# High feature parts on GpSimd, an earlier first normalisation and two earlier conversions in a two-layer graph kernel

## The chip, the core and the metric

The kernel runs on one core of a Trainium2 chip. TensorE (PE) multiplies, VectorE (DVE), ScalarE (ACT) and GpSimd (POOL) do the elementwise work, and SyncE (SP) issues the transfers. The metric is device time in microseconds (us) of one execution; less is better.

## The reference, cut to what matters

`x` is 4096 x 256, `adj` is 4096 x 4096 of zeros and ones (all fp32), and the weights are 256 x 256.

```python
hidden = x @ W0 + b
x1 = layernorm(x + (adj != 0) @ hidden / deg[:, None])       # deg: column sums of (adj != 0)
mx = x1 @ W1
res = tanh(|mx| / |x1| * artanh(|x1|)) * mx / |mx|           # per row; |.| is the row's length
gamma = max(2 / (1 - |res|^2), 1e-15)
two_mean = adj @ (gamma * res) / clamp(adj @ (gamma - 1))
# a_mean, alpha = row sums of adj, tanh/artanh per row, relu between two maps, then
out = layernorm(x1 + u)
```

Each of the two products with `adj` reads all of it, 64 MB.

## The kernel before, in words

Rows are handled as 32 tiles of 128, four tiles make a quad, and there are eight quads. `adj` is read twice as 64 chunks of 512 x 512. Chunk `n` of the first product (0 to 63) belongs to output block `n // 8` and input quad `n % 8`; the second product has 64 more, called m 0 to 63 here (n = 64 + m). SP loads a chunk to `raw` (3 buffers), ACT writes it in the rounded fp32 form to `ring` (`convert`, L255; 3 buffers), and PE multiplies it with `feats`. `feats` holds each feature row twice, a rounded high part and the low part that is left, so that two matmuls give nearly fp32. In the first product DVE also makes byte marks of each chunk (`mark`, L527) and counts degrees.

Every engine works through an order written out by hand, in program order, with semaphores between engines. The stage that the change touches lies between the two products:

- The last output block of the first product is chunks 56 to 63. Between the four output tiles of each of chunks 56 to 62, PE does the work of one quad of the next layer (`middle`): `transpose_x1` (L452) twice, then `dense1` (L462, `mx = x1 @ W1`) twice. The last quad is worked in m 3.
- DVE adds the low sums of block 6 (`add_low`, L536), takes the row statistics of a quad (`spreads`: L556, L549, L552), asks POOL for the square roots, and writes the normalised rows (`normalised`, L572), for which PE's transposes wait. The loop asks for the statistics of quad q before it normalises quad q - 1.
- ACT copies transposed rows out (`store_x1T`, L273), copies `mx` and takes its squared lengths (`store_mx`, L277 and L281), converts chunks, and computes Ln and tanh when DVE asks (`function`, L238, with a load of the next function's table in some places). It also computed the high part of the second product's features (`high_features`, L295), four tiles a quad: `mx` times a scale per row, rounded.
- DVE turns lengths into scales in five groups (`x1_lengths`, `mx_lengths`, `weigh`; WEIGHTS are groups of 8, 8, 8, 4, 4 tiles), and makes the low parts (`low_features`, L652) from the high ones.
- POOL computes powers when asked (`power`, L200): `spread_roots` and `length`. At the start it makes the low parts of the first product's features (L191).

m 0 needs `ring` of chunk 64, the features of quad 0 and the eighth block's sums taken out of PSUM (`store_high(7)` on ACT, `add_low(7)` on DVE).

Of the kernel before, what the change touches and what calls it, by code (L numbers as in the profile page):

```python
# [7 lines left out]
F = 256  # L8
T = N // P
C = 4  # L10
Q = T // C
W = C * P
CHUNKS = Q * Q
# [13 lines left out]
ALU = mybir.AluOpType  # L27
ACT = mybir.ActivationFunctionType
# [14 lines left out]
def adj_resnorm(nc, x, x_cols, adj_cols, w0, bias, w1, out):  # L43
# [3 lines left out]
    with ExitStack() as ctx:  # L47
        def sb(name, shape, dt=F32):
            return ctx.enter_context(nc.sbuf_tensor(name, shape, dt))

        def sem(name):
            return ctx.enter_context(nc.semaphore(name))

        feats = sb("feats", [P, T, FW], F32R)
# [21 lines left out]
        one = {n: sb(n, [P, T]) for n in (  # L76
            "deg", "inv_deg", "ratio", "mx_ss", "nom_ss", "u_ss", "x_norm", "v1", "v2", "v3", "arg", "fun",
            "mx_square", "mx_norm", "scale", "gamma1", "coef", "inv_den", "alpha", "den", "u_square", "u_norm",
            "variance", "rstd", "warm")}
# [3 lines left out]
        mx = x_again  # L83
# [22 lines left out]
        chunk_done = sem("chunk_done")  # L106
# [8 lines left out]
        scale_ready = sem("scale_ready")  # L115
        hi1_done = sem("hi1_done")
# [59 lines left out]
        @block.gpsimd  # L176
        def _(pool):
            pool.memset(ident[:, :], 0.0).then_inc(const_ready, 1)
            pool.wait_ge(const_ready, 1)
            pool.affine_select(out=ident[:, :], in_=ident[:, :], compare_op=ALU.not_equal, fill=1.0, base=0,  # L180
                               pattern=[[-1, P]], channel_multiplier=1).then_inc(const_ready, 1)
            pool.memset(exponents[:, 0, :], -0.5)
            pool.memset(exponents[:, 1, :], 0.5)
            pool.memset(halves[:, :, :], 0.5)
            pool.memset(one["warm"][:, :], 0.5)
            pool.memset(feats[:, :, 2 * F + 1:2 * F + 2].bitcast(F32), 1.0)
            pool.memset(feats[:, :, 2 * F + 3:FW].bitcast(F32), 0.0).then_inc(const_ready, 1)

            for t in range(T):
                pool.wait_ge(hi_done, t + 1)  # L190
                pool.tensor_tensor(feats[:, t, F:2 * F], hid[:, t % HIDS, :], feats[:, t, 0:F].bitcast(F32),  # L191
                                   ALU.subtract).then_inc(split_done, 1)

            class Asked:
                made = 0

            def power(dst, src, exponent):
                Asked.made += 1
                pool.wait_ge(pow_arg, Asked.made)
                pool.tensor_tensor(dst, src, exponent, ALU.pow).then_inc(pow_done, 1)  # L200

            def spread_roots(q):
                at = slice(C * q, C * (q + 1))
                power(roots[:, :, at], spread[:, :, at], exponents[:, :, at])

            def length(g):
                at = slice(*WEIGHTS[g])
                power(one["mx_norm"][:, at], one["mx_square"][:, at], halves[:, 0, at])

            pool.wait_ge(const_ready, 3)  # L210
            for q in range(Q - 1):
                spread_roots(q)
            length(0)
            length(1)
            length(2)
            spread_roots(Q - 1)
            length(3)
            length(4)
            for g in range(len(SECOND)):
                at = slice(*SECOND[g])  # L220
                power(pair_roots[:, :, at], pair[:, :, at], halves[:, :, at])
                power(one["u_norm"][:, at], one["u_square"][:, at], halves[:, 0, at])
                power(one["rstd"][:, at], one["variance"][:, at], exponents[:, 0, at])

        @block.scalar
        def _(act):
# [8 lines left out]
            def function(at, which, following):  # L235
                Asked.made += 1
                act.wait_ge(act_arg, Asked.made)
                act.activation(one["fun"][:, at], one["arg"][:, at], which).then_inc(act_done, 1)  # L238
                if following is not None:
                    warm(following)  # L240
# [5 lines left out]
            def convert(n):  # L246
                if n < CHUNKS:
                    act.wait_ge(marked, n + 1)
                    src = marks[:, n % BYTES, :, :]
                else:  # L250
                    act.wait_ge(raw_landed[n % RAW], 16 * (n // RAW + 1))
                    src = raw[:, n % RAW, :, :]
                if n >= RING:
                    act.wait_ge(chunk_done, n - RING + 1)
                act.activation(ring[:, n % RING, :, :], src, ACT.Copy).then_inc(ring_ready, 1)  # L255
# [28 lines left out]
            def middle(q, between):  # L284
                if q > 0:
                    store_mx(2 * q - 1)
                store_x1T(2 * q)
                convert(between)
                store_x1T(2 * q + 1)
                store_mx(2 * q)  # L290

            def high_features(q):
                act.wait_ge(chunk_done, CHUNKS - Q + q + 1)
                for t in range(C * q, C * (q + 1)):
                    act.activation(feats[:, t, 0:F], mx[:, t, :], ACT.Identity, scale=one["scale"][:, t:t + 1])\  # L295
                        .then_inc(hi1_done, 1)

            def store_sums(b):
                for c in range(C):
                    t = C * b + c  # L300
                    wait_tile(Q + b, c)
                    act.activation(sums[:, t, :], acc[:, c, 0:G], ACT.Copy).then_inc(sums_stored, 1)
                    act.wait_ge(squares_stored, t)
                    act.activation(junk[:, :], acc[:, c, 0:F], ACT.Square,  # L304
                                   accum_out=one["nom_ss"][:, t:t + 1]).then_inc(squares_stored, 1)
# [23 lines left out]
            middle(4, CHUNKS - 2)  # L329
            function(slice(*WEIGHTS[0]), ACT.Tanh, None)  # L330
            function(slice(*WEIGHTS[1]), ACT.Tanh, None)
            act.wait_ge(scale_ready, 1)
            high_features(0)
            middle(5, CHUNKS - 1)
            act.wait_ge(scale_ready, 2)
            high_features(1)
            high_features(2)
            middle(6, CHUNKS)
            function(slice(*WEIGHTS[2]), ACT.Tanh, None)
            high_features(3)  # L340
            store_mx(2 * 7 - 1)
            convert(CHUNKS + 1)
            store_high(Q - 1)
            act.wait_ge(scale_ready, 3)
            high_features(4)
            convert(CHUNKS + 2)
            high_features(5)
            function(slice(*WEIGHTS[3]), ACT.Tanh, ACT.Ln)
            convert(CHUNKS + 3)
            act.wait_ge(scale_ready, 4)  # L350
            high_features(6)
            function(slice(*LENGTHS[1]), ACT.Ln, ACT.Tanh)
            convert(CHUNKS + 4)
            store_x1T(14)
            store_x1T(15)
            store_mx(14)
            convert(CHUNKS + 5)
            store_mx(15)
            function(slice(*WEIGHTS[4]), ACT.Tanh, ACT.Ln)
            act.wait_ge(scale_ready, 5)  # L360
            high_features(7)
            convert(CHUNKS + 6)
            convert(CHUNKS + 7)

# [127 lines left out]
        def _(dve):  # L492
# [3 lines left out]
            def link(ins):  # L496
                Steps.made += 1
                ins.then_inc(step, 1)
                dve.wait_ge(step, Steps.made)

            class Asked:
                pow, act = 0, 0
# [57 lines left out]
            def spreads(q):  # L560
                at = slice(C * q, C * (q + 1))
                dve.wait_ge(x_landed[q // 2], 16)
                dve.wait_ge(sum_ready, C * (q + 1))
                statistics(range(C * q, C * (q + 1)), residual0)
                dve.tensor_scalar(spread[:, 1, at], moments[:, at, 1], float(F), 1e-38, ALU.mult, ALU.max)
                link(dve.tensor_scalar(spread[:, 0, at], moments[:, at, 1], LN_EPS, None, ALU.add))
                return ask_power()

            def normalised(q, asked):
                dve.wait_ge(pow_done, asked)  # L570
                for t in range(C * q, C * (q + 1)):
                    dve.tensor_scalar(nodes[:, t, :], nodes[:, t, :], moments[:, t, 0:1], roots[:, 0, t:t + 1],  # L572
                                      ALU.subtract, ALU.mult).then_inc(x1_ready, 1)
# [94 lines left out]
            degrees()  # L668
            asked = spreads(0)
            add_low(Q - 2)  # L670
            for q in range(1, Q - 1):
                following = spreads(q)
                normalised(q - 1, asked)
                asked = following
# [14 lines left out]
            asked = spreads(Q - 1)  # L689
# [118 lines left out]
```

## Time and profile before

| | |
|---|---|
| time, median of 3 runs | 600.26 us (599.06 to 600.27) |
| the profiled execution | 598.35 us, span 596.6 us |
| PE busy | 552.9 us, 93% of the span |
| ACT busy | 367.5 us, 62% |
| DVE busy | 333.8 us, 56% |
| POOL busy | 69.7 us, 12% |
| mean granted clock of TensorE | 0.974 of full speed |
| moved by DMA | 148.06 MB, mean 248 GB/s |

The span is from the first to the last instruction; the rest of the profiled execution's time lies around it. Busy shares are averages over the whole span; a stage between the products takes only a sixth of it and has to be read by itself.

### The profile page before, as it was taken

How to read it: one execution, taken by the hardware profiler on the slowest of the kernel's cores; microseconds unless marked ns; L12 is line 12 of the kernel's file. 1: busy time of each engine (PE TensorE's matmuls, PEld its weight loads, DVE VectorE, ACT ScalarE, POOL GpSimd, SP SyncE). 2: the span in 40 equal slices, each digit the busy share in tenths (PEclk: the TensorE clock that was granted, in tenths of full speed). 3: DMA queues.
4: the chain of work that ended last, by engine and by line, in shares of the span. 5: the costliest groups of instructions: out<-in, count | busy, mean ns of one | idle time of the engine just before them, and what ended most of it. 6: DMA issues, size and time to landing. Idle time of an engine off the chain costs nothing.

```text
span 596.6 us, 9212 instructions
## 1 busy us (share of the span) xinstructions
PE 552.9 (93%) x3392; PEld 496.7 (83%) x3392; DVE 333.8 (56%) x1246; ACT 367.5 (62%) x526; POOL 69.7 (12%) x72
## 2 busy tenths in 40 slices
PE   6899999999999999699998889999999999999930
PEld 5778888888888888588778889999999999999930
DVE  3798985777785858898448320054204430346444
ACT  1655555555555555567896876578647865696731
POOL 2570000000000000232212000011101110112011
PEclk9999999999999999999999889999999999999975
DMA  8969895959894949200014468767876787768710
GB/s 299 418 246 410 331 407 232 419 222 406 302 419 169 415 153 410 76 0 1 2 70 142 161 241 305 276 224 296 299 272 257 276 293 283 277 241 315 273 55 36
DMA packets 22558, 148.06 MB, mean 248 GB/s; under 512 B 2416, under 2 KB 3056, under 8 KB 6128
## 3 DMA queue, kind: packets, MB, share of 16 engines
q1 hardware_dynamic: 22512, 147.47, 65.0%
q8 instruction: 27, 0.44, 0.3%
q14 instruction: 19, 0.16, 0.1%
HBM read 143.26 MB, written 4.19 MB: 247 GB/s over the span
## 4 chain that ended last, share of the span: by engine, by line
PE 81%; ACT 6%; DVE 5%; DMA 4%; issue 2%; POOL 1%; SPq 0%; POOLq 0%; DVEq 0%; ACTq 0%
PE banks L412 38%; PE banks L436 19%; PE banks L438 19%; DMA raw<-in_adj_cols_dram 4%; PE banks L462 3%; ACT ring L255 2%; ACT feats L295 1%; PE banks L396 1%; PE banks L452 1%; ACT junk L281 1%; ACT wide L277 1%; DVE marks L527 1%; DVE nodes L556 1%; DVE feats L652 1%; DVE stats L549 0%
## 5 line engine op out<-in xcount | busy, mean ns | idle before, releaser
L436 PE MATMUL banks<-feats,ring 128*128 128x260 f32 x1024 | 247.8, 286 | 5.6 <-ACT ring L255 4.4
L412 PE MATMUL banks<-feats,ring 128*128 128x512 f32 x1024 | 246.7, 399 | 0.1
L438 PE MATMUL banks<-feats,ring 128*128 128x256 f32 x1024 | 246.7, 283 | 0.0
L412 PEld LDWEIGHTS banks<-feats,ring 128*128 128x128 f32 x1024 | 192.0, 189 | 43.5 <-issue 0.4
L436 PEld LDWEIGHTS banks<-feats,ring 128*128 128x128 f32 x1024 | 194.8, 190 | 6.5 <-ACT ring L255 6.4
L438 PEld LDWEIGHTS banks<-feats,ring 128*128 128x128 f32 x1024 | 194.9, 190 | 0.1
L255 ACT ACTIVATE ring<-marks 128x2048 fp32r<-128x2048 uint8 x64 | 122.5, 1915 | 90.3 <-PE banks L412 86.0
L527 DVE TENSOR_SCALAR_CACHE_REDUCE marks<-raw 128x512 uint8<-128x512 f32 x256 | 158.7, 681 | 20.2 <-DMA raw<-in_adj_cols_dram 19.8
L255 ACT ACTIVATE ring<-raw 128x2048 fp32r<-128x2048 f32 x64 | 121.4, 1910 | 50.9 <-PE banks L438 50.9
L711 DVE COPY alpha<-wide 128x8 f32<-128x8 f32 (+1 forms) x5 | 0.8, 169 | 102.4 <-ACT junk L304 102.4
L200 POOL TENSOR_TENSOR roots<-spread,exponents 128x8 f32<-128x8 f32 x8 | 13.1, 1638 | 236.0 <-DVEq L506 236.0
L396 PE MATMUL banks<-w_sb,wide 128*128 128x256 f32 x128 | 30.2, 397 | 7.5 <-DMA wide<-in_x_cols_dram 5.3
L396 PEld LDWEIGHTS banks<-w_sb,wide 128*128 128x128 f32 x128 | 25.2, 199 | 12.1 <-issue 8.2
L536 DVE TENSOR_TENSOR nodes<-banks,nodes 128x256 f32<-128x256 f32 x32 | 12.6, 422 | 33.4 <-ACT nodes L267 33.4
L200 POOL TENSOR_TENSOR pair_roots<-pair,halves 128x16 f32<-128x16 f32 (+1 forms) x5 | 12.0, 2394 | 127.2 <-DVEq L506 127.2
L191 POOL TENSOR_TENSOR feats<-nodes,feats 128x256 fp32r<-128x256 f32 x32 | 22.4, 730 | 19.5 <-ACT feats L244 19.5
L549 DVE BATCH_NORM_STATS2 stats<-nodes 128x6 f32<-128x256 f32 x64 | 22.2, 413 | 0.5
L527 DVE DVE_READ_ACCUMULATOR marks<-raw 128x1 f32 x256 | 21.1, 82 | 0.0
L238 ACT ACTIVATE fun<-arg 128x8 f32<-128x8 f32 (+2 forms) x17 | 3.4, 201 | 27.4 <-DVEq L511 27.4
L233 ACT ACT_TABLE_LOAD x14 | 18.0, 1283 | 0.3
L462 PE MATMUL banks<-w_sb,x1T_sb 128*128 128x256 f32 x64 | 15.4, 384 | 2.0 <-ACT x1T_sb L273 1.9
L518 DVE TENSOR_TENSOR nodes<-banks,bias_sb 128x256 f32<-128x256 f32 x32 | 11.5, 416 | 9.4 <-DMA bias_sb<-in_bias_dram 8.4
(104 smaller groups left out, 345.6 us busy)
## 6 DMA issues: line engine op xcount, KB each, us to landing
raw<-in_adj_cols_dram SPq DMA_DIRECT2D x128, 1024.0 KB, 5.2
wide<-in_x_cols_dram SPq DMA_DIRECT2D x8, 512.0 KB, 13.8
wide<-in_x_dram SPq DMA_DIRECT2D x4, 1024.0 KB, 8.3
out_dram<-nodes SPq DMA_DIRECT2D x8, 512.0 KB, 7.9
w_sb<-in_w_dram SPq DMA_DIRECT2D x2, 256.0 KB, 4.0
bias_sb<-in_bias_dram SPq DMA_DIRECT2D x1, 128.0 KB, 6.6
```

Of the source, the lines that this page charges most:

```text
L191: pool.tensor_tensor(feats[:, t, F:2 * F], hid[:, t % HIDS, :], feats[:, t, 0:F].bitcast(F32), ALU.subtract).then_inc(split_done, 1)
L200: pool.tensor_tensor(dst, src, exponent, ALU.pow).then_inc(pow_done, 1)
L233: act.activation(one["warm"][:, 1:2], one["warm"][:, 0:1], which).then_inc(warmed, 1)
L255: act.activation(ring[:, n % RING, :, :], src, ACT.Copy).then_inc(ring_ready, 1)
L396: last = pe.matmul(banks[:, t % BANKS, 0:F], xT[:, q, k, c * P:(c + 1) * P], w0_sb[:, k, :], start=(k == 0), stop=(k == KT - 1))
L412: last = pe.matmul(acc[:, i, :], ring[:, n % RING, c, i * P:(i + 1) * P], feats[:, C * q + c, 0:2 * F], start=(q == 0 and c == 0), stop=(q ...
L436: pe.matmul(acc[:, i, 0:G], columns, feats[:, t, F:FW], start=(t == 0), stop=False)
L438: last = pe.matmul(acc[:, i, 0:F], columns, feats[:, t, 0:F], start=False, stop=(t == T - 1))
L462: last = pe.matmul(p_dense[:, u % 2, h * F:(h + 1) * F], x1T[u % 2][:, h * F + k * P:h * F + (k + 1) * P], w1_sb[:, k, :], start=(k == 0), ...
L527: last = dve.tensor_scalar(marks[:, n % BYTES, c, :], raw[:, n % RAW, c, :], 0.0, None, ALU.not_equal, ALU.add, accum_out=deg_parts[:, C * ...
L536: dve.tensor_tensor(nodes[:, t, :], acc[:, c, F:2 * F], nodes[:, t, :], ALU.add)\
L549: last = dve.bn_stats(stats[:, t, :], nodes[:, t, :])
```

## The change

ACT no longer computes the high parts; POOL does, as `tensor_scalar` with a scale per row, in a `high_features` of its own placed among its powers. DVE normalises the first quad directly after it has asked for that quad's roots and added block 6, ahead of the statistics of the second quad. On ACT the conversion of chunk 67 moves ahead of the fourth group's tanh and that of chunk 68 moves ahead of the second Ln (`convert(CHUNKS + 3)` and `convert(CHUNKS + 4)`, the latter now directly behind the tanh).

```diff
+            def high_features(q, weights):                      # on POOL
+                pool.wait_ge(scale_ready, weights)
+                pool.wait_ge(chunk_done, CHUNKS - Q + q + 1)
+                for t in range(C * q, C * (q + 1)):
+                    pool.tensor_scalar(feats[:, t, 0:F], mx[:, t, :], one["scale"][:, t:t + 1], None, ALU.mult)\
+                        .then_inc(hi1_done, 1)
             length(0)
             length(1)
+            high_features(0, 1)
+            high_features(1, 1)
+            high_features(2, 2)
             length(2)
+            high_features(3, 2)
+            high_features(4, 3)
             spread_roots(Q - 1)
             length(3)
+            high_features(5, 3)
+            high_features(6, 4)
             length(4)
+            high_features(7, 5)
...
-            def high_features(q):                               # on ACT
-                act.wait_ge(chunk_done, CHUNKS - Q + q + 1)
-                for t in range(C * q, C * (q + 1)):
-                    act.activation(feats[:, t, 0:F], mx[:, t, :], ACT.Identity, scale=one["scale"][:, t:t + 1])\
-                        .then_inc(hi1_done, 1)
...
             function(slice(*WEIGHTS[1]), ACT.Tanh, None)
-            act.wait_ge(scale_ready, 1)
-            high_features(0)
             middle(5, CHUNKS - 1)
-            act.wait_ge(scale_ready, 2)
-            high_features(1)
-            high_features(2)
             middle(6, CHUNKS)
             function(slice(*WEIGHTS[2]), ACT.Tanh, None)
-            high_features(3)
             store_mx(2 * 7 - 1)
             convert(CHUNKS + 1)
             store_high(Q - 1)
-            act.wait_ge(scale_ready, 3)
-            high_features(4)
             convert(CHUNKS + 2)
-            high_features(5)
+            convert(CHUNKS + 3)
             function(slice(*WEIGHTS[3]), ACT.Tanh, ACT.Ln)
-            convert(CHUNKS + 3)
-            act.wait_ge(scale_ready, 4)
-            high_features(6)
+            convert(CHUNKS + 4)
             function(slice(*LENGTHS[1]), ACT.Ln, ACT.Tanh)
-            convert(CHUNKS + 4)
...
             function(slice(*WEIGHTS[4]), ACT.Tanh, ACT.Ln)
-            act.wait_ge(scale_ready, 5)
-            high_features(7)
             convert(CHUNKS + 6)
             convert(CHUNKS + 7)
...
             add_low(Q - 2)
-            for q in range(1, Q - 1):
+            normalised(0, asked)
+            asked = spreads(1)
+            for q in range(2, Q - 1):
                 following = spreads(q)
                 normalised(q - 1, asked)
                 asked = following
```

## Rows read from the trace of the kernel before

**Rows 1.** Waits, 244 to 356 us: engine, line, releaser; total us, times, longest.

```profile
PE banks L452 <- DVE nodes L572: 4.6, 1, 4.6
...
PE banks L436 <- ACT ring L255: 4.4, 2, 2.4
...
PE banks L462 <- ACT x1T_sb L273: 1.9, 2, 1.3
```

**Rows 2.** Windows: length; busy PE, PEld, DVE, ACT, POOL; granted clock; DMA share; GB/s.

```profile
246.50:251.10 4.60, 0.01 (x1) 0.01 (x1) 4.35 (x17) 0.99 (x2) 0.81 (x1) 0.99 0.00 0
251.10:255.42 4.32, 4.32 (x17) 3.66 (x18) 4.19 (x16) 2.99 (x3) 0.83 (x1) 0.62 0.01 4
260.72:268.77 8.05, 8.05 (x42) 6.82 (x41) 7.73 (x26) 5.86 (x14) 3.27 (x2) 1.00 0.00 0
...
329.70:339.50 9.80, 9.75 (x56) 9.15 (x56) 3.52 (x17) 8.11 (x16) 0.00 (x0) 0.84 0.58 217
349.50:353.40 3.90, 3.90 (x20) 3.90 (x21) 0.00 (x0) 3.53 (x2) 0.00 (x0) 0.56 0.66 244
```

**Rows 3.** Timeline of PE: start, us, line, operation, count, idle before and its releaser.

```profile
287.57 1.89 PE L462 MATMUL banks<-w_sb,x1T_sb 128*128 128x256 f32 x8
...
297.05 1.99 PE L462 MATMUL banks<-w_sb,x1T_sb 128*128 128x256 f32 x8 [1.28 <-ACT x1T_sb L273]
...
315.60 0.36 PE L436 MATMUL banks<-feats,ring 128*128 128x260 f32 x1 [1.23 <-DVE nodes L536]
...
335.20 1.99 PE L462 MATMUL banks<-w_sb,x1T_sb 128*128 128x256 f32 x8
...
349.49 0.39 PE L436 MATMUL banks<-feats,ring 128*128 128x260 f32 x1 [1.98 <-ACT ring L255]
```

**Rows 4.** Timeline of DVE, same columns.

```profile
246.36 1.66 DVE L556 SCALAR_TENSOR_TENSOR nodes<-nodes,inv_deg,wide 128x256 f32<-128x256 f32 x4
...
250.30 1.38 DVE L572 TENSOR_SCALAR nodes<-nodes,moments,roots 128x256 f32<-128x256 f32 x4
...
255.55 1.38 DVE L572 TENSOR_SCALAR nodes<-nodes,moments,roots 128x256 f32<-128x256 f32 x4
...
280.78 0.19 DVE L583 TENSOR_TENSOR arg<-v 128x28 f32<-128x28 f32 x1
...
292.64 0.16 DVE L641 TENSOR_TENSOR scale<-v 128x8 f32<-128x8 f32 x1
...
324.31 1.66 DVE L652 SCALAR_TENSOR_TENSOR feats<-wide,scale,feats 128x256 fp32r<-128x256 f32 x4
...
329.36 0.16 DVE L583 TENSOR_TENSOR arg<-v 128x4 f32<-128x4 f32 x1
```

**Rows 5.** Timeline of ACT, same columns.

```profile
282.97 0.22 ACT L238 ACTIVATE fun<-arg 128x28 f32<-128x28 f32 x1
...
286.10 0.59 ACT L273 ACTIVATE x1T_sb<-banks 128x512 f32<-128x512 f32 x1
...
296.40 0.59 ACT L273 ACTIVATE x1T_sb<-banks 128x512 f32<-128x512 f32 x1
...
326.14 0.20 ACT L238 ACTIVATE fun<-arg 128x4 f32<-128x4 f32 x1 [5.35 <-DVEq L511]
...
327.76 1.89 ACT L255 ACTIVATE ring<-raw 128x2048 fp32r<-128x2048 f32 x1
...
345.93 1.71 ACT L295 ACTIVATE feats<-wide,scale 128x256 fp32r<-128x256 f32 x4 [0.35 <-DVEq L642]
```

**Rows 6.** Timeline of POOL, same columns.

```profile
1.18 0.29 POOL L180 TENSOR_SCALAR_AFFINE_SELECT ident<-ident 128x128 f32<-128x128 f32 x1 [0.24 <-POOL ident L178]
...
10.67 2.79 POOL L191 TENSOR_TENSOR feats<-nodes,feats 128x256 fp32r<-128x256 f32 x4 [8.78 <-ACT feats L244]
...
322.09 1.41 POOL L200 TENSOR_TENSOR mx_norm<-mx_square,halves 128x4 f32<-128x4 f32 x1
...
342.56 1.01 POOL L200 TENSOR_TENSOR mx_norm<-mx_square,halves 128x4 f32<-128x4 f32 x1 [19.06 <-DVEq L506]
```

## The prediction, on record before the change was run

> **What bounds the kernel now.** The page gives PE 93% of the span, an average that hides one stage. I read the waits between the products first. PE waits there six times: 4.6 us for the first normalised rows, 2.4 and 2.0 us for conversions, 1.3 and 0.6 us for transposed rows that ACT copies out (together 1.9) and once 1.2 us for block 7's sums [rows 1, 3]. The same view of the whole span lists no wait of PE after 349.5, so from there PE sets the pace and the loads keep up: whatever m 6 starts earlier, the end comes earlier.
>
> Second I read windows, for the clock. After the waits of 4.6, 2.4 and 2.0 us the granted clock averages 0.62, 0.84 and 0.56 over 4.32, 9.80 and 3.90 us, a mix of the 2.4 and the 1.2 GHz level; that loses 0.38 x 4.32 = 1.6, 0.16 x 9.80 = 1.6 and 0.44 x 3.90 = 1.7 us [rows 2]. After the wait of 1.28 us the eight matmuls take 1.99 us, hardly more than the 1.89 us of the undisturbed ones at 287.57, so a short wait costs only itself [rows 3]. Waits (12.1) and lost clock (4.9) make 17 us, which is the most that this change can reach.
>
> Third I read the timelines of DVE, ACT and POOL for what ends each wait. All of it is summed below as "how much earlier than before", place by place; a gain at one place is carried on only as far as the next engine lets it.
>
> **Place 1, the first quad.** The first rows wait behind the second quad's statistics: those start at 246.36 and the normalisation at 250.30; PE starts its transposes 0.8 us after it [rows 2, 4]. Moved ahead, the normalisation can start at 246.36, since its roots were asked for long before, and PE's 4.6 us fall to about 0.7, with no loss of clock. That would be 5.5 us, but PE then reaches the second quad's transposes at 255.2, and these rows are no earlier: DVE does the same work by then in another order, and the second normalisation still starts at 255.55 [rows 4]. PE starts at 255.55 + 0.8 = 256.3 instead of 260.7 (where the third window of the rows starts) [rows 2]. **Gain 4.4 us.** Later quads follow: PE takes 8.05 us a quad [rows 2], DVE 5.2 (250.30 to 255.55) [rows 4].
>
> **Place 2, the first Ln.** A gain that ACT's order takes back. ACT reaches the Ln of all 28 lengths at 282.97 [rows 5], paced by PE; 4.4 us earlier is 278.6. But DVE's argument, whose time is not moved, starts at 280.78 [rows 4] and ACT sees it 0.26 us later, at 281.04. ACT is thus only 1.9 us earlier, and its copy of transposed rows moves from 286.10 to 284.17 [rows 5]. PE starts 0.65 us after such a copy starts (296.40 against 297.05) [rows 3, 5], at 284.82 instead of 287.57 [rows 3]; it is ready at 283.2 and waits 1.6 us. **Gain 2.75 us here.** I take the wait as one without loss of clock, being nearer to 1.28 than to 1.98.
>
> **Place 3, high parts 0 to 3 off ACT.** Four high parts take ACT 1.6 us (the profile's 1.71 us less overlap) [rows 5]. ACT runs 2.6 us earlier at the first tanh, because PE and ACT are 2.75 and 1.9 early and ACT waits there for PE; without quad 0's high parts, the copy at 296.40 comes at 296.4 - 2.6 - 1.6 = 292.2 and frees PE at 292.87, just when PE gets there. The gain at 297.05 is 4.2 us. Quads 1 and 2 (3.2 us) leave too, so the next wait of this kind (0.6 us) goes; quad 3 leaves the path to the copies of block 7's sums. From 297.05 to 315.60 PE has 16.4 us of its own work (18.55 less waits of 0.6 and 1.23 and about 0.3 to refill after them), so m 0 could start at 309.3; I leave 0.5 of the 1.23 us for those copies. **Gain at m 0 5.8 us: 315.60 becomes 309.8** [rows 3].
>
> What hides this work on POOL: quad 0's scale is written at 292.64 before [rows 4], and 2.6 us earlier after; POOL starts at 290.4. The third length is asked for at about 299.4, when ACT has copied that group's `mx`. Twelve rows fit if one takes no more than 0.75 us. If they don't, the third tanh's argument comes late, but ACT reaches that tanh only at 304.3, so another 3 us are covered.
>
> **The price of a row on POOL** is not in the trace: no `tensor_scalar` by a scale per row runs there. Below is the one-input select of half the width, 0.29 us; above is the two-input subtraction of the same width and the same rounded output, 2.79 us for four, so 0.70 a row [rows 6]. I take 0.5, half way, and keep both ends.
>
> **Place 4, conversions and the fourth tanh.** The conversion of chunk 67 now needs only m 0's end and is done by 315.4; PE's 2.4 us and 1.6 us of lost clock before m 3 go. But ACT then waits for DVE's fourth argument, as it did for 5.35 us [rows 5]. DVE's chain to it (sums, statistics, normalisation, low parts of quads 4 and 5) starts from m 0's sums, 5.8 us earlier, so the tanh moves from 326.14 to 320.3 [rows 5] if quad 5's high parts are there. POOL can start them after the roots and the fourth length, near 317.7 (before, that length ended at 323.5) [rows 6]; four rows of 0.5 end at 319.7, and DVE's low parts would end at 320.1 (324.31 + 1.66 - 5.8) [rows 4]: just in time. One wait I add: next to DVE's low-part rows the POOL power of four columns took 1.41 us and alone 1.01 [rows 6], so POOL lost 0.4 us, about one low-part row (1.66 for four) [rows 4]. With it the tanh is at 320.7. Tanh, table and settling take 1.62 us (326.14 to 327.76), conversion 68 1.8 [rows 5], so ACT is at the Ln at 324.1; the Ln's argument is asked for by then (329.36 - 5.8 + 0.26 = 323.8, plus the same 0.4) [rows 4]. 1.62 more, then a copy, 0.65 to PE: 326.5 instead of 335.20 [rows 3]. PE in m 3 gets there at 325.05, and waits about 1.4 us. **Gain 8.7 us.** The low parts' other waits for POOL, on quads 4, 6 and 7, have slack of several us.
>
> **Place 5, the last tanh.** The order from here to the last tanh moves with PE's two dense steps, 8.7 us. ACT was ready for quad 7's high parts at 345.93 - 0.35 = 345.58, and began the conversion for m 6 1.96 us after that; these 1.96 us go [rows 5]. So 349.49 - 8.7 - 1.96 = 338.8 [rows 3], when PE is at 338.5: the wait shrinks from 2.0 to 0.3, and the 1.7 us of clock are not lost. **Gain 10.7 + 1.7 = 12.4 us**, of which nothing can be lost later but for loads. These start from `ring`'s conversions and have 3.8 us for one; the DMA share of 0.58 and 0.66 in the last two windows leaves room [rows 2].
>
> **Sum.** 4.4 - 1.65 + 3.05 + 2.9 + 3.7 = 12.4. The profiled execution's 598.35 (span 596.6 and 1.75 around it) becomes 585.95; the median of the runs lies 1.9 above that execution, so 600.26 - 12.4 = 587.9.
>
> **Rivals.**
> 1. *The clock falls at a wait of about 1.5 us* (place 2 or 4). It would lose 1.7 us, as after 1.98 us [rows 2]: 589.6. Between 1.28 and 1.98 us the trace has nothing.
> 2. *POOL and DVE get in each other's way.* Each high-part row waits for a low-part row and the reverse: quad 5 then comes 1.1 us late, the Ln's chain on DVE beside quad 6's rows 1 more. PE's wait in m 3 becomes 3 to 3.5 us, the clock falls after it (1.6), and after the slow dense steps m 6 is late again (1.7 not won): 12.4 - 1.7 - 1.6 - 1.7 = 7.4 gained, or 593; if only POOL waits, 590. For it speaks the 0.4 us above; against it, that the same two DVE rows show no loss beside POOL's power (1.66 us). The Trainium skill, page "SBUF — State Buffer", section "Who interferes with whom", says that a DVE instruction with two SBUF inputs contends with a GpSimd instruction that reads SBUF, and that whichever issues second is blocked until the first ends. By that rule the time is the 593 of this rival; the longer power in the rows agrees with it for POOL, and no row shows DVE blocked.
> 3. *The other side: a row on POOL costs far more than the subtraction.* From 0.75 us a row the third length is late, from about 1.0 the third tanh and the low parts of quad 3, which stand ahead of block 7's sums on DVE. At 1.5 us, 290.4 + 12 x 1.5 + 1.6 + 6 = 316 for quad 3, the sums and m 0 are no earlier than before, and quad 5 then delays the fourth tanh by what the rest gains; that is the point from which it decides. At 1.6 us m 0 starts at 318.6, 3 later than before: 603. Against it: twice the price of a two-input row.
> 4. *The gains are given back*, because ACT waits for the same DVE answers at the same times: 600. Against it: only the first Ln's time is fixed; every later answer depends on PE or on ACT's freed time.
>
> **Chances.** Forecast 0.42; rival 1 0.18; rival 2 0.28 (a row of 0.7 to 1.4 us on POOL counted in it, with 590 to 599); rival 3 0.07; rival 4 0.05. Within 0.2% (1.2 us), about what a measurement can tell, lies most of rival 4 and a little of 2 and 3: 0.05; slower 0.05; faster 0.90. The range: 2 us below the forecast, for a row of 0.29 us and waits shorter than worked out, up to 595.5, past the 593 of rival 2: 585.5 to 595.5, with some 0.2 outside.
>
> **What would show it.** PE's wait at 246.5 under 1 us and a new one near 255; ACT waiting about 2.4 us for DVE at the first Ln; no wait before m 3, one of 1 to 2 us within it; POOL rows of 0.3 to 0.7 us, start to start; m 6 some 11 us earlier at full clock. The prediction is wrong if POOL rows take over 0.75 us, if low parts (0.4 us a row) get longer beside them, or if the clock falls after the waits in places 2 and 4.

## The result and the profile after

The changed kernel takes 590.5 us in the median of four runs (589.5 to 592.54), against 599.66 us of the kernel before: a ratio of 0.9866 with a 95% interval of 0.9843 to 0.9888, so 8.0 us less (6.7 to 9.4); the two medians differ by 9.2. The forecast was 587.9 us, with a range from 585.5 to 595.5. The profiled spans differ by 596.6 - 588.2 = 8.4 us.

PE's waits between the products, as its timeline after shows them (start, us, line, operation, and the idle time before with its releaser):

```profile
247.54 0.66 PE L448 MATMUL banks<-ident,nodes 128*128 128x128 f32 x4 [0.66 <-DVE nodes L568]
...
256.80 0.66 PE L448 MATMUL banks<-ident,nodes 128*128 128x128 f32 x4 [1.02 <-DVE nodes L568]
...
285.31 1.99 PE L458 MATMUL banks<-w_sb,x1T_sb 128*128 128x256 f32 x8 [1.46 <-ACT x1T_sb L288]
...
310.71 0.36 PE L432 MATMUL banks<-feats,ring 128*128 128x260 f32 x1 [0.92 <-DVE nodes L532]
...
328.97 3.27 PE L458 MATMUL banks<-w_sb,x1T_sb 128*128 128x256 f32 x8 [2.83 <-ACT x1T_sb L288]
```

Five waits with 6.9 us in all stand in place of the 12.1 us before [rows 1, 3]. The waits before m 3 and m 6 are gone. Four of the five are where the forecast put them and within some 0.4 us as long (0.7, 1.1, 1.6, 0.5). The last is not: 2.83 us where 1.4 were forecast. What follows it is in the windows of that stretch (columns: length; busy time of PE, PEld, DVE, ACT, POOL; granted clock; DMA share; GB/s):

```profile
326.20:328.97 2.77, 0.00 (x0) 0.00 (x0) 2.28 (x12) 2.60 (x6) 2.66 (x3) 1.00 0.43 118
328.97:333.36 4.39, 4.39 (x16) 3.80 (x17) 2.11 (x8) 1.49 (x4) 0.00 (x0) 0.61 0.42 172
333.36:342.60 9.24, 9.24 (x73) 9.03 (x72) 3.00 (x16) 7.37 (x14) 2.55 (x3) 1.00 0.31 113
```

PE is idle for 2.8 us, then runs for 4.39 us at a granted clock of 0.61, between its levels of 1.2 and 2.4 GHz, which loses another 0.39 x 4.39 = 1.7 us. At m 6 PE now works without a wait. Before, it lost 2.0 us and 1.7 us of clock there [rows 2, 3].

What held up PE in m 3 is read back over three engines. First ACT's timeline: the first Ln, the conversion of chunk 67, the fourth tanh, the second Ln, and the copy of transposed rows for which PE waits:

```profile
281.52 0.23 ACT L253 ACTIVATE fun<-arg 128x28 f32<-128x28 f32 x1 [2.32 <-DVEq L507]
...
314.85 1.92 ACT L270 ACTIVATE ring<-raw 128x2048 fp32r<-128x2048 f32 x1 [2.43 <-PE banks L434]
323.04 0.21 ACT L253 ACTIVATE fun<-arg 128x4 f32<-128x4 f32 x1 [6.28 <-DVEq L507]
...
326.71 0.21 ACT L253 ACTIVATE fun<-arg 128x4 f32<-128x4 f32 x1
...
328.34 0.58 ACT L288 ACTIVATE x1T_sb<-banks 128x512 f32<-128x512 f32 x1
```

The tanh waits 6.28 us for DVE. DVE's timeline, with quad 5's low parts and the tanh's argument behind them:

```profile
319.68 0.69 DVE L648 SCALAR_TENSOR_TENSOR feats<-wide,scale,feats 128x256 fp32r<-128x256 f32 x1
320.59 0.69 DVE L648 SCALAR_TENSOR_TENSOR feats<-wide,scale,feats 128x256 fp32r<-128x256 f32 x1 [0.21 <-POOL feats L214]
321.49 0.69 DVE L648 SCALAR_TENSOR_TENSOR feats<-wide,scale,feats 128x256 fp32r<-128x256 f32 x1 [0.21 <-POOL feats L214]
322.39 0.48 DVE L648 SCALAR_TENSOR_TENSOR feats<-wide,scale,feats 128x256 fp32r<-128x256 f32 x1 [0.21 <-POOL feats L214]
322.80 0.15 DVE L623 TENSOR_TENSOR arg<-mx_norm,ratio 128x4 f32<-128x4 f32 x1
```

Each row starts 0.90 us after the one before and waits for POOL. POOL's own timeline, rows 0 to 11, 12 to 15, 16 to 19, the fourth length, and quad 5's rows:

```profile
290.90 11.62 POOL L214 TENSOR_SCALAR feats<-wide,scale 128x256 fp32r<-128x256 f32 x12 [3.33 <-DVEq L638]
...
304.15 3.63 POOL L214 TENSOR_SCALAR feats<-wide,scale 128x256 fp32r<-128x256 f32 x4
307.98 4.23 POOL L214 TENSOR_SCALAR feats<-wide,scale 128x256 fp32r<-128x256 f32 x4 [0.20 <-DVEq L638]
...
317.25 1.38 POOL L200 TENSOR_TENSOR mx_norm<-mx_square,halves 128x4 f32<-128x4 f32 x1
318.41 3.95 POOL L214 TENSOR_SCALAR feats<-wide,scale 128x256 fp32r<-128x256 f32 x4
```

A row takes 3.63 / 4 = 0.91 us, and 4.23 / 4 = 1.06 us beside DVE's low parts of quad 3 and the sums behind them; 0.5 was forecast and 0.70 was its upper bound [rows 6]. The twelve rows ahead of the third length end at 302.5, so that this length and the third tanh's argument are late:

```profile
304.19 0.45 DVE L623 TENSOR_TENSOR arg<-mx_norm,ratio 128x8 f32<-128x8 f32 x1 [1.15 <-POOL mx_norm L200]
```

The argument is there at 304.64 and ACT gets to that tanh at 304.96, so of the 3 us of cover at most 0.3 were left. Quad 5 had no such cover.

**Theory:** the price of a row on POOL was mis-sized, and through quad 5's rows, DVE's low parts behind them and the fourth tanh behind these, it costs PE 1.4 us more in m 3 and the clock after it. **Rivals:** the price is made by DVE's use of the same memory; or the wait in m 3 comes from ACT's own queue of table loads and conversions, whenever the tanh starts; or one part of the change carries all of it.

### The profile page after: what moved, and what is told of

The parts are those of the page before. It is cut to its first block, busy times and chain, and to the rows that moved or that the text cites. A ratio compares the mean times of both kernels' runs of the same rounds, so it can differ in the third digit from the quotient of the medians.

```text
span 588.2 us, 9215 instructions
## 1 busy us (share of the span) xinstructions
PE 550.2 (94%) x3392; PEld 493.6 (84%) x3392; DVE 340.6 (58%) x1246; ACT 355.7 (60%) x494; POOL 100.3 (17%) x104
## 4 chain that ended last, share of the span: by engine, by line
PE 77%; DVE 10%; POOL 4%; DMA 4%; issue 3%; ACT 1%; SPq 0%; POOLq 0%; DVEq 0%; ACTq 0%
PE banks L408 35%; PE banks L432 20%; PE banks L434 19%; DMA raw<-in_adj_cols_dram 4%; POOL feats L214 2%; DVE nodes L552 2%; DVE stats L545 2%; DVE nodes L568 1%; PE banks L392 1%; POOL mx_norm L200 1%; PE banks L458 1%; DVE marks L523 1%; DVE moments L548 0%; DVE feats L648 0%; ACT junk L320 0%
## 5 line engine op out<-in xcount | busy, mean ns | idle before, releaser
L214 POOL TENSOR_SCALAR feats<-wide,scale 128x256 fp32r<-128x256 f32 x32 | 30.8, 977 | 8.8 <-DVEq L638 8.8
L458 PE MATMUL banks<-w_sb,x1T_sb 128*128 128x256 f32 x64 | 16.6, 406 | 4.3 <-ACT x1T_sb L288 4.3
L458 PEld LDWEIGHTS banks<-w_sb,x1T_sb 128*128 128x128 f32 x64 | 12.6, 200 | 7.1 <-ACT x1T_sb L288 5.1
```

The lines of the kernel that those rows point to most:

```text
L214: pool.tensor_scalar(feats[:, t, 0:F], mx[:, t, :], one["scale"][:, t:t + 1], None, ALU.mult)\
L458: last = pe.matmul(p_dense[:, u % 2, h * F:(h + 1) * F], x1T[u % 2][:, h * F + k * P:h * F + (k + 1) * P], w1_sb[:, k, :], start=(k == 0), ...
```

## The experiments

Each ratio is to the kernel before on the same chip. Line numbers are those of each kernel.

**One part alone: the first quad.**

```diff
             add_low(Q - 2)
-            for q in range(1, Q - 1):
+            normalised(0, asked)
+            asked = spreads(1)
+            for q in range(2, Q - 1):
```

> Only the first quad's normalisation is moved; the high parts stay on ScalarE and the conversions where they were. Theory (the gain is taken back at the first Ln): PE's wait for the first rows falls from 4.6 to about 0.7 us, the second quad's transposes come about 4 us earlier, then ScalarE waits about 2.4 us for the first Ln and everything after it is 2 to 2.7 us earlier: some 2.3 us gained in all. Rival (the first quad carries the change): 4 us or more stay to the end.

Measured: 594.84 us, ratio 0.9945 (0.9925 to 0.9964), 3.3 us less. PE's timeline at the second quad's transposes, at the dense steps of the fifth and sixth quad, and at m 6:

```profile
256.45 0.66 PE L452 MATMUL banks<-ident,nodes 128*128 128x128 f32 x4 [1.02 <-DVE nodes L572]
...
284.95 1.99 PE L462 MATMUL banks<-w_sb,x1T_sb 128*128 128x256 f32 x8 [1.44 <-ACT x1T_sb L273]
294.64 1.99 PE L462 MATMUL banks<-w_sb,x1T_sb 128*128 128x256 f32 x8 [1.37 <-ACT x1T_sb L273]
...
347.10 0.39 PE L436 MATMUL banks<-feats,ring 128*128 128x260 f32 x1 [1.98 <-ACT ring L255]
```

and ACT's at the first Ln:

```profile
281.17 0.23 ACT L238 ACTIVATE fun<-arg 128x28 f32<-128x28 f32 x1 [2.31 <-DVEq L511]
```

The second quad starts at 256.45 where it was 260.7, 4.3 us earlier; ACT waits 2.31 us at the Ln, and at 294.64 (297.05 before) and 347.10 (349.49) 2.4 us are left [rows 3]. This is the loss at the first Ln that place 2 forecast. The times alone, 2.2 to 4.5 us less by the interval, would leave room for the rival; the trace does not.

**One part alone: the high parts on POOL** (the part of the diff on POOL, with ACT's lines of high parts removed and its conversions left in their order).

> Only the high parts move to GpSimd; the first quad and the conversions stand as before. Theory (a GpSimd row takes 0.92 us, not the 0.5 that was forecast, and quad 5's rows hold up the fourth tanh): quads 0 to 3 are hidden, m 0 comes about 3 us earlier, but the fourth tanh only about 1 us earlier, the conversion of chunk 67 behind it makes PE wait about 4 us before m 3, and some 3 to 5 us are gained at m 6. Rival (the high parts off ScalarE are worth what was forecast for a row of 0.5 us): 6 to 7 us.

Measured: 595.24 us, ratio 0.9953 (0.9938 to 0.9968), 2.8 us less (1.9 to 3.7), just under the theory's 3 to 5 and far from the rival's 6 to 7. PE's timeline at m 0 and m 3:

```profile
313.40 0.36 PE L432 MATMUL banks<-feats,ring 128*128 128x260 f32 x1 [0.87 <-DVE nodes L532]
...
329.29 0.59 PE L432 MATMUL banks<-feats,ring 128*128 128x260 f32 x1 [4.21 <-ACT ring L270]
```

and ACT's at the fourth tanh:

```profile
325.72 0.21 ACT L253 ACTIVATE fun<-arg 128x4 f32<-128x4 f32 x1 [10.56 <-DVEq L507]
```

m 0 is 2.2 us earlier than before (315.60), but the tanh only 0.4 (326.14), and m 3 behind it only 0.4 [rows 3, 5]. ACT has 10.6 us of idle time ahead of this tanh: the time taken off ACT is not what was short there. What is gained comes at m 6, where quad 7's high parts no longer stand ahead of the conversion; in the view of the waits (engine, line, releaser; total us, times, longest) PE has only the one at m 3 for a conversion, where two stood before [rows 1]:

```profile
PE banks L432 <- ACT ring L270: 4.2, 1, 4.2
```

**One part alone: the two conversions.**

```diff
             high_features(5)
+            convert(CHUNKS + 3)
             function(slice(*WEIGHTS[3]), ACT.Tanh, ACT.Ln)
-            convert(CHUNKS + 3)
+            convert(CHUNKS + 4)
             act.wait_ge(scale_ready, 4)
             high_features(6)
             function(slice(*LENGTHS[1]), ACT.Ln, ACT.Tanh)
-            convert(CHUNKS + 4)
```

> Only the two conversions move: chunk 67's ahead of the fourth tanh, chunk 68's directly behind it and ahead of quad 6's high parts and the second Ln. Theory: PE's 2.4 us before m 3 go, but ScalarE's second copy of transposed rows is only about 1.8 us earlier, so that PE waits some 2.3 us inside m 3 and the clock falls there in place of before m 3; the clock at m 6 is won, 2 to 3.5 us in all. Rival (the wait only changes its place): nothing.

Measured: 596.72 us, ratio 0.9965 (0.9945 to 0.9985), 2.1 us less. PE's timeline in m 3 and at m 6:

```profile
332.63 3.58 PE L462 MATMUL banks<-w_sb,x1T_sb 128*128 128x256 f32 x8 [2.38 <-ACT x1T_sb L273]
...
348.51 0.39 PE L436 MATMUL banks<-feats,ring 128*128 128x260 f32 x1 [1.89 <-ACT ring L255]
```

The wait moved from before m 3 into it, with the clock lost there (eight matmuls in 3.58 us), as expected; that m 6 would win its clock back was wrong in this execution, for the wait of 1.89 us is still there and the granted clock is 0.68 over the 3.89 us after it. The ten executions of this kernel differ more than its gain: four took 593.5 to 595.2 us at a mean granted clock of 0.979, six 596.2 to 598.2 us at 0.973 to 0.976, and the trace is of one of the six. The three parts multiply to 0.9945 x 0.9953 x 0.9965 = 0.9864, the ratio of the whole change: no part carries it alone, and as far as ratios known to 0.002 each can tell, none spoils another.

**The price of a row by itself.** Ahead of the changed kernel's work, on tiles not yet in use (ScalarE waits for all of it; an extract with comments for the reader, in which `scaled` is one `tensor_scalar` a row):

```diff
+            scaled(nodes[:, 2, 0:1], feats[:, T - 6:T, 0:F])     # per row, rounded fp32 out
+            scaled(nodes[:, 2, 0:1], nodes[:, 4:10, :])          # per row, fp32 out
+            scaled(0.5, nodes[:, 10:16, :])                      # a constant
+            for t in range(16, 22):
+                pool.tensor_tensor(nodes[:, t, :], nodes[:, 0, :], nodes[:, 2, :], ALU.mult).then_inc(tried, 1)
+            pool.wait_ge(tried, 25)                              # DVE starts 12 rows of its own here
+            scaled(nodes[:, 2, 0:1], feats[:, T - 18:T - 6, 0:F])
```

> The changed kernel with a trial ahead of its work: on GpSimd, while VectorE is idle, six rows of 256 scaled by a value per row into rounded fp32, six into plain fp32, six scaled by a constant, six two-input multiplications; then twelve scaled rows while VectorE does twelve two-input rows. ScalarE waits for all of it, so the whole run is some 25 us longer and its time means nothing. Theory (the price is the operation's own): 0.9 us start to start alone, the same with a constant or nearly, 0.7 for the two-input row, and not over 1.1 beside VectorE. Rival (VectorE's use of the same memory makes the price): 0.5 alone and 0.9 beside it. In both, VectorE's rows, 0.40 alone, get longer beside GpSimd if the two share a port.

POOL's timeline of the trial, from one profiled execution (the rows into fp32 in two views, by a value per row and by a constant):

```profile
2.62 5.43 POOL L196 TENSOR_SCALAR feats<-nodes 128x256 fp32r<-128x256 f32 x6
8.03 5.42 POOL L196 TENSOR_SCALAR nodes<-nodes 128x256 f32<-128x256 f32 x6
...
13.41 4.92 POOL L196 TENSOR_SCALAR nodes<-nodes 128x256 f32<-128x256 f32 x6
18.30 4.12 POOL L202 TENSOR_TENSOR nodes<-nodes 128x256 f32<-128x256 f32 x6
22.53 11.65 POOL L196 TENSOR_SCALAR feats<-nodes 128x256 fp32r<-128x256 f32 x12
```

and DVE's twelve rows beside the last of these groups:

```profile
22.46 6.15 DVE L675 SCALAR_TENSOR_TENSOR feats<-nodes 128x256 fp32r<-128x256 f32 x12 [22.46 <-POOL nodes L202]
```

Alone, a row scaled by a value per row takes 5.43 / 6 = 0.91 us into rounded fp32 and 5.42 / 6 = 0.90 into fp32, so the rounding costs next to nothing; by a constant it takes 4.92 / 6 = 0.82; the two-input row takes 4.12 / 6 = 0.69. The price is the operation's own, and the first rival falls. The two do get in each other's way, but little: DVE's rows take 6.15 / 12 = 0.51 us each, where four took 1.66 before [rows 4] (from the second on, 0.69 or 0.70 and 0.47 us in turn), and POOL's twelve rows take 11.65 us instead of 12 x 0.91 = 10.9, so the six or seven of them that ran beside DVE lost some 0.1 us each.

**The wait for quad 5 taken out: the fourth tanh first.**

```diff
-            low_features(5)
             weigh(3, m3)
             logarithm = x1_lengths(1)
+            low_features(5)
             low_features(6)
```

> The changed kernel with one more edit: on VectorE the fourth group's weights and the second Ln's argument stand ahead of the low parts of quad 5, which wait for GpSimd's rows. Theory (quad 5's rows on GpSimd hold up the fourth tanh, and with it PE in m 3): the tanh moves from 323.0 to about 319.5, PE's 2.8 us in m 3 shrink to under 0.5, the clock does not fall there, and m 6 comes about 4 us earlier than in the changed kernel: 12 us against before. Rival (the table loads and conversions between the two functions, or the load of chunks, set m 3 and m 6): within 1 us of the changed kernel, 8 against before.

Measured: 584.43 us, ratio 0.9769 (0.9746 to 0.9793), 13.8 us less than before. POOL and its prices are as in the changed kernel. ACT's timeline at the tanh and the Ln:

```profile
318.22 0.21 ACT L253 ACTIVATE fun<-arg 128x4 f32<-128x4 f32 x1 [2.71 <-DVEq L507]
...
322.54 0.20 ACT L253 ACTIVATE fun<-arg 128x4 f32<-128x4 f32 x1 [0.80 <-DVEq L507]
```

and PE's at the dense step that waited 2.83 us:

```profile
324.80 1.99 PE L458 MATMUL banks<-w_sb,x1T_sb 128*128 128x256 f32 x8
```

PE has no wait in m 3 and keeps its clock. 13.8 us is more than the 12 expected, but some 0.9 of it lies ahead of the stage: in this trace DVE ends block 6's sums and goes on at 245.51, and before at 246.36 [rows 4], with the same program up to there. The edit also puts DVE's own work on quad 5's low parts (1.66 us where it doesn't wait) behind the tanh's argument, so it doesn't weigh POOL's rows alone; the next run does. ACT's queue between tanh and copy is the same and doesn't matter: the second rival falls. Of all the kernels tried, this has the lowest time and the lowest ratio.

**The same wait shortened from the other side: quads 4 and 5 back on ACT**, and the changed kernel again beside it.

```diff
...
             convert(CHUNKS + 2)
+            act.wait_ge(scale_ready, 3)
+            act_features(4)
+            act_features(5)
             convert(CHUNKS + 3)
...
```

In the lines not shown POOL no longer makes these two quads' rows, and DVE's low parts of them wait for ACT.

> The changed kernel with the high parts of quads 4 and 5 alone back on ScalarE, ahead of the conversion of chunk 67, where it waits for VectorE anyway. Theory: quad 5's low parts no longer wait for GpSimd, the fourth tanh comes about 1.5 us earlier than in the changed kernel, PE's wait in m 3 falls to about 1.4 us and the clock does not fall there: about 3 us less than the changed kernel, 11 less than before. Rival (ScalarE's time is what counts, so work on it delays the conversions): slower than the changed kernel by up to 3.2 us.

> The changed kernel itself, for a comparison on one chip with the two others: 8 to 9 us less than before, as in its first runs.

Measured: 585.81 us, ratio 0.9797 (0.9778 to 0.9816); the changed kernel on the same chip 590.64 us, 0.9861 (0.9821 to 0.9901). With quads 4 and 5 on ACT, ACT's timeline at the tanh:

```profile
320.14 0.21 ACT L252 ACTIVATE fun<-arg 128x4 f32<-128x4 f32 x1 [3.55 <-DVEq L515]
```

and PE's at m 0 and at the dense step:

```profile
309.59 0.36 PE L440 MATMUL banks<-feats,ring 128*128 128x260 f32 x1 [0.59 <-DVE nodes L540]
...
326.07 1.99 PE L466 MATMUL banks<-w_sb,x1T_sb 128*128 128x256 f32 x8 [1.04 <-ACT x1T_sb L287]
```

The wait falls from 2.83 to 1.04 us with no clock lost, and 3.2 us more work on ACT make the kernel 4.8 us faster than the changed one, where 3 were expected: they fill time in which ACT waited for DVE. The tanh comes 320.14 - 309.59 = 10.55 us after m 0, as it did before the change (326.14 - 315.60 = 10.54) [rows 3, 5], against 12.3 in the changed kernel: POOL's rows of quad 5 cost it 1.8 us.

**Cheaper rows on POOL**, by the two-input form:

```diff
-                    pool.tensor_scalar(feats[:, t, 0:F], mx[:, t, :], one["scale"][:, t:t + 1], None, ALU.mult)
+                    pool.tensor_tensor(feats[:, t, 0:F], mx[:, t, :], one["scale"][:, t:t + 1].broadcast_to((P, F)), ALU.mult)
```

> The changed kernel with each high-part row on GpSimd made by a two-input multiplication, the scale broadcast along the row, in place of the scaling by a value per row. Theory (the price of a GpSimd row sets the fourth tanh): a row takes 0.70 us in place of 0.92, quad 5's four rows end 0.9 us earlier, and so do the fourth tanh and PE in m 3, whose wait of 2.8 us shrinks to about 1.9; 0.9 us less than the changed kernel, or 2.5 less if the clock no longer falls there. Rival (the rows' price doesn't set it): no difference to the changed kernel.

Measured: 591.42 us, ratio 0.9896 (0.9860 to 0.9932), not to be told from the changed kernel's 590.64 beside it. By its letter the rival wins, but its reason is not what the trace shows. POOL's timeline, rows of quads 5 and 6:

```profile
317.47 2.49 POOL L214 TENSOR_TENSOR feats<-wide,scale 128x256 fp32r<-128x256 f32 x4
323.85 2.32 POOL L214 TENSOR_TENSOR feats<-wide,scale 128x256 fp32r<-128x256 f32 x4 [3.89 <-DVEq L638]
```

DVE's, at the operations ahead of the second Ln:

```profile
323.86 0.62 DVE L598 TENSOR_TENSOR x_norm<-roots 128x4 f32<-128x4 f32 x1
...
325.10 0.53 DVE L575 TENSOR_SCALAR v<-x_norm 128x4 f32<-128x4 f32 x1
```

and PE's at the dense step:

```profile
329.02 2.85 PE L458 MATMUL banks<-w_sb,x1T_sb 128*128 128x256 f32 x8 [3.78 <-ACT x1T_sb L288]
```

Quad 5 is done in 2.49 instead of 3.95 us. But DVE's operations on four columns, some 0.16 us each where POOL is idle (329.36 in [rows 4]), take 0.53 to 0.62 us beside POOL's two-input rows of quad 6, one after the other in the chain to the second Ln, and PE waits 3.78 us, with a granted clock of 0.61 over the 4.38 us after it.

**The same, with quad 6's rows held back** until DVE has that chain behind it:

```diff
             logarithm = x1_lengths(1)
+            dve.sem_inc(second_asked, 1)
...
+            pool.wait_ge(second_asked, 1)
             high_features(6, 4)
```

> The kernel with two-input rows on GpSimd, and one wait more: quad 6's rows start only when VectorE has asked for the second Ln and made its series. Theory (VectorE's small operations, 0.2 us alone, take up to 0.6 us beside two-input rows on GpSimd, and that gave back what the cheaper rows won): the second Ln comes about 1.5 us earlier than with two-input rows alone, PE's wait in m 3 falls from 3.8 to about 2.3 us, and the time is 1 to 2 us less. Rival (something else, such as the conversion of chunk 68, sets the second Ln): no difference.

Measured: 589.54 us, ratio 0.9835 (0.9820 to 0.9850). DVE's timeline at one of the same operations:

```profile
325.19 0.17 DVE L577 TENSOR_SCALAR v<-x_norm 128x4 f32<-128x4 f32 x1
```

and PE's at the dense step:

```profile
328.39 1.99 PE L460 MATMUL banks<-w_sb,x1T_sb 128*128 128x256 f32 x8 [2.23 <-ACT x1T_sb L290]
```

The operation is back at 0.17 us and the wait shrinks by 1.55 us, as the theory had it; the time shrinks by more than the 1 to 2 us expected (0.9896 to 0.9835), for the clock no longer falls. So with two-input rows DVE's loss beside them took the gain. What the cheaper rows win by themselves is little: the fourth tanh comes 322.66 - 310.73 = 11.9 us after m 0, 0.4 less than in the changed kernel, not the 0.9 expected, because beside quad 5's rows DVE's last normalisation takes 1.97 in place of 1.46 us and the two small operations behind it 0.58 and 0.54. The changed kernel with quad 6's rows held back was not run. The interval of this run lies below that of the kernel with cheaper rows alone (0.9860 to 0.9932), but overlaps that of the changed kernel, from which the time does not tell it apart.

**A last edit to the fastest kernel: block 7's sums ahead of quad 3's low parts.**

```diff
+            add_low(Q - 1)
             low_features(3)
-            add_low(Q - 1)
```

> The kernel with the fourth group's weights ahead of quad 5's low parts, and block 7's sums on VectorE ahead of quad 3's low parts. Theory (these low parts, lengthened beside GpSimd, are what holds up the sums): PE's 0.9 us before m 0 fall to about 0.5, so 0.4 us less than without this edit, hardly to be told apart. Rival (ScalarE's copies of the sums set m 0): no difference, and a little more where quad 3's low parts come late.

Measured: 586.74 us, ratio 0.9795 (0.9779 to 0.9811), against 0.9769 (0.9746 to 0.9793) without the edit: a miss, if anything slower. PE's timeline at m 0 and in m 3:

```profile
309.76 0.36 PE L432 MATMUL banks<-feats,ring 128*128 128x260 f32 x1 [0.59 <-DVE nodes L532]
...
326.75 1.99 PE L458 MATMUL banks<-w_sb,x1T_sb 128*128 128x256 f32 x8 [1.57 <-ACT x1T_sb L288]
```

The wait before m 0 falls from 0.9 to 0.59 us as expected, but the low parts now stand in DVE's chain to the fourth tanh, and a new wait of 1.57 us appears in m 3, 1.3 us net by the two waits; the intervals of the two kernels overlap. The expectation had looked at m 0 alone.

## Why the prediction was right, and what was off

The time lies in the range, but 2.6 us above the forecast, whose sum was for rows of 0.5 us. What happened is a case to which the prediction gave 0.28: rows of 0.7 to 1.4 us, counted in rival 2, with 590 to 599. All three of its signs of being wrong came: POOL's rows take over 0.75 us, quad 5's low parts get longer beside them (0.69 us, and 0.48 for the last, which has no row beside it), and the clock falls after the wait in place 4 (in place 2 it does not). The number fits because the range was made wide for the rivals, not because the forecast's own working was right there.

- **Place 1 held**: 0.66 us where 0.7 was forecast, and the second quad held back to 256.80 (256.3 forecast; the profiled execution after reaches its first normalisation 0.4 us later than the one before did, so the two agree within 0.1).
- **Place 2 held**: ACT waits 2.32 us for the first Ln's argument (2.4 forecast), PE 1.46 us (1.6), with no loss of clock. Alone, the first quad keeps 2.4 of its 4.3 us in the trace.
- **Place 3 held in its result**: m 0 at 310.71, which is 309.8 plus the 0.4 us above and 0.5 more. The wait there is 0.92 us where 0.5 was left for ACT's copies. With block 7's sums ahead of quad 3's low parts it is 0.59, so about 0.3 us of it came by these low parts, behind the late third length. What hides POOL's first rows was right, but the cover was nearly used up: the rows are 0.9 us, above the 0.75 us from which the forecast let the third length come late.
- **Place 4 failed in one term: "I take 0.5, half way".** A row costs 0.91 us by itself. "Four rows of 0.5 end at 319.7" became 318.4 + 3.95 = 322.4, and "just in time" became 1.4 us late: the tanh comes 323.04 - 310.71 = 12.3 us after m 0 and not 320.7 - 309.8 = 10.9. The wait in m 3 grows by the same, from 1.4 to 2.83 us, and the clock falls after it. The chain of waits was right: with quads 4 and 5 back on ACT the tanh is at 10.55 and the wait is 1.04 us, and with quad 5's low parts behind the tanh's argument there is none.
- **Place 5 held**: no wait and no lost clock at m 6.
- **The sum**: 12.4 less 1.4 in m 3 and 1.7 of clock is 9.3, less about 0.9 by which the stage is late at m 0 is 8.4, the difference of the spans.
- **The bounds** on the unseen price were the real mistake. The two-input row of 0.70 us was taken as the most that a one-input row can cost; the range nevertheless held the time, because rival 2 carried rows of 0.7 to 1.4 us.
- **Rival 2's mechanism** is there, but small in the changed kernel. DVE's four low parts of quad 5 wait for POOL because of the rows' own price (3.63 of quad 5's 3.95 us, by quad 3's rows); the 0.2 us that DVE loses on three of them isn't what makes them late, for after each it still waits 0.21 us for POOL. The rule of the Trainium skill ("SBUF — State Buffer", section "Who interferes with whom") that the second to issue is blocked until the first ends goes too far for these rows: in the trial DVE's rows beside POOL's grew by 0.1 us on average, not by the 0.9 us of a POOL row. Beside two-input rows the traces come nearer to it: there DVE's small operations last 0.53 to 0.62 us, about as long as a POOL row (2.32 / 4 = 0.58).
- **Rivals 3 and 4** did not decide. Of rival 3 the first step came, as worked out for rows over 0.75 us: the third length is late, but the third tanh isn't. Against rival 4, all parts of the change gain, and no gain is given back whole. **Rival 1's** clock fell, but for a wait of 2.83 us, not of 1.5.

## What to carry to other kernels

Where an operation has not run on an engine in the trace, a row with more inputs is no upper bound of its price; keep it a bound only if the sum survives twice that price, and otherwise look for the instruction on the path that waits for it. Work moved to an idle engine is free only where the order of its readers leaves slack: here the fix was not a cheaper row but to let the arguments of the fourth tanh and the second Ln overtake the low parts that wait for those rows, which is a change of order alone. What that order gives in the kernel before, without the rows on POOL, was not run. When an in-order engine waits 6 us for an answer (ACT's fourth tanh), neither its own load nor what precedes it is the bound; follow the answer back to its first late piece.

## What the runs showed of the hardware that was not expected

- On GpSimd a 128x256 row with one input and a scale per row takes 0.91 us into rounded fp32 and 0.90 into fp32 (0.82 by a constant), longer than the two-input row with 0.69 us; with the second input broadcast along the row it takes 4.62 / 8 = 0.58 to 2.51 / 4 = 0.63 us. POOL's timeline of the kernel with quad 6 held back, quads 0 and 1, then 2:

```profile
290.16 4.62 POOL L215 TENSOR_TENSOR feats<-wide,scale 128x256 fp32r<-128x256 f32 x8 [3.29 <-DVEq L640]
295.22 2.51 POOL L215 TENSOR_TENSOR feats<-wide,scale 128x256 fp32r<-128x256 f32 x4 [0.44 <-DVEq L640]
```

- VectorE's operations on four columns suffer more beside GpSimd's two-input rows than its long rows: from 0.17 to 0.53 or 0.62 us each, where four low parts go from 1.66 to 2.45 us (quad 3's, with quad 6 held back), 0.2 us a row. So do operations with one input in SBUF as well as those with two.
- The length of PE's wait alone does not tell whether the clock falls. After 1.98 us (before, at m 6) the clock averaged 0.56 [rows 2], after 1.89 us (conversions alone, at m 6) 0.68, and after 2.38 us (conversions alone) eight matmuls took 3.58 us; after 2.23 us (quad 6 held back) they took 1.99 us. Nor is the loss the same in two executions of one kernel: in the trace of the changed kernel run again, the wait in m 3 is 2.82 us, and the clock is 0.50 over the next 4.37 us and 0.78 over 4.20 more, 3.1 us lost instead of 1.7. Of that kernel's four executions three took 590.5 to 591.0 us at a mean clock of 0.978 and one 587.3 us at 0.983, so the clock can move a time by 3 us here. After the 2.23 us the windows, of the wait and of the stretch behind it (columns as above), show the full clock; why is open:

```profile
326.16:328.39 2.23, 0.00 (x1) 0.00 (x0) 1.85 (x9) 2.20 (x6) 0.64 (x2) 1.00 0.36 121
328.39:332.70 4.31, 4.31 (x24) 3.92 (x25) 3.33 (x9) 2.65 (x7) 1.87 (x3) 1.00 0.46 188
```
